# Macaron block on 8 cores: order of the first transposes and copies, and who makes the last chunk's y and the first two results

### What is the reference?

```python
x = x + 0.5 * ffn(layernorm(x))          # x: (4, 1024, 128)
x = x + attn(layernorm(x), wq, wk, wv, wg, wo)
x = x + 0.5 * ffn(layernorm(x))

def ffn(x):                               # a constant 128x128 matrix in effect
    y_freq = einsum('bnd,do->bno', fft(x), w_real + 1j * w_imag)
    return real(ifft(y_freq)) + bias

def attn(x):                              # 8 heads, key 16, value 32, retention
    q, k, v, g = x @ wq, x @ wk * 16 ** -0.5, x @ wv, x @ wg
    qk = einsum('bhik,bhjk->bhij', turned(q), turned(k)) * decay_mask
    qk = qk / clip(abs(qk.sum(-1)), 1.0)
    out = einsum('bhij,bhjd->bihd', qk, v)
    out = out * rsqrt(mean(out * out) + 1e-5)
    return (silu(g) * out).reshape(b, s, 256) @ wo
```

### What was edited?

- PE's order in front: first factor, second factor, transpose of own pair 0, half bias, transpose of own pair 1 (was: first factor, half bias, second factor, both transposes). ScalarE copies the first factor before its first root, and takes the half bias behind the second root. VectorE copies the second factor between its two own statistics (was: behind both inverses).
- The multiplication that gives y of chunk 3 moves from GpSimd to VectorE, ahead of the second residuals, with a semaphore of its own.
- The results of chunks 0 and 1 were one VectorE instruction each. They are now a ScalarE copy out of PSUM with the scale rs3, and a GpSimd addition of xb2. The stores wait on `s_res_early` for them.
- In the last stage PE does the transposes of y 3 ahead of those of x2 0 and 1, and out projection 3 ahead of last transform 0. ScalarE copies y 3 ahead of x2 0.

```diff
--- before.py
+++ after.py
@@ -78,6 +78,7 @@
         v_o = sb("v_o", [128, OWN, HEADS, VA])
         sg, og = sb("sg", [128, OWN, HEADS, VAL]), sb("o_gated", [128, OWN, HEADS, VAL])
         state = sb("state", [128, OWN, HEADS * VA])
+        res_s = sb("res_scaled", [128, 2, D])
         probs = sb("probs", [128, 2, QUAD, 2, 2, CHUNK])
         osq = sb("osq", [128, OWN, HEADS, VA])
         ms, root, rstd = (sb(n, [128, OWN, HEADS]) for n in ("ms", "root", "rstd"))
@@ -141,6 +142,7 @@
                              "kt_in_psum", "kt"))
         s_kp_ps, s_tcp, s_tsp, s_krp, s_ksum, s_ksum2, s_g_ps, s_g = (
             sem(n) for n in ("k_p_in_psum", "kp_cos", "kp_sin", "k_p", "k_sum", "k_sum2", "g_in_psum", "g"))
+        s_y_last, s_scaled, s_res_early = sem("y_last"), sem("f2_scaled"), sem("res_early")
         s_sc = [sem("scores0"), sem("scores1")]
         s_pr = [sem("probs0"), sem("probs1")]
         s_vg_ps, s_v, s_sg, s_st_ps, s_st, s_o = (
@@ -163,7 +165,10 @@
             sp.dma_start(tab_p[:], keys_pre).then_inc(s_tab_p, 16)
             sp.dma_start(wo[:], w_out).then_inc(s_wo_in, 16)
             for t in range(OWN):
-                sp.wait_ge(s_res, t + 1)
+                if t < 2:
+                    sp.wait_ge(s_res_early, t + 1)
+                else:
+                    sp.wait_ge(s_res, t - 1)
                 sp.dma_start(out[:, t, :], res[:, t, :]).then_inc(s_out, 16)
             sp.wait_ge(s_out, 16 * OWN)
 
@@ -266,6 +271,11 @@
                 pool.wait_ge(s_x2, t + 1)
                 pool.wait_ge(s_mu_b, t // 2 + 1)
                 tt(xb2[:, t, :], x2[:, t, :], mu_b[:, t, :], ALU.add).then_inc(s_xb2, 1)
+
+            def third_added(t):
+                pool.wait_ge(s_scaled, t + 1)
+                pool.wait_ge(s_xb2, t + 1)
+                tt(res[:, t, :], res_s[:, t, :], xb2[:, t, :], ALU.add).then_inc(s_res_early, 1)
 
             constants_set()
             centered(x_o, xm_o, bn_o, 0, s_xo0, s_bn1o, s_xmo)
@@ -290,10 +300,11 @@
             gated_scaled(0)
             gated_scaled(1)
             gated_scaled(2)
-            gated_scaled(3)
             third_biased(0)
             third_biased(1)
             third_biased(2)
+            third_added(0)
+            third_added(1)
             third_biased(3)
 
         @block.scalar
@@ -390,15 +401,20 @@
                 act.wait_ge(s_bn3, t)
                 activate(sd3[:, t:t + 1], bn3[:, t, 2:3], ACT.Sqrt, scale=1.0 / D, bias=eps_t[:]).then_inc(s_sd3, 1)
 
+            def third_scaled(t):
+                act.wait_ge(s_f2, t + 1)
+                act.wait_ge(s_rs3, 1)
+                activate(res_s[:, t, :], ps_y[t][:, F2], ACT.Copy, scale=rs3[:, t:t + 1]).then_inc(s_scaled, 1)
+
             def x2_transposed(t):
                 act.wait_ge(s_x2t_ps, t + 1)
                 copy(x2t[:, t, :], ps_y[t][:, X2T]).then_inc(s_x2t, 1)
 
+            first_copy()
             own_sd(0)
-            first_copy()
+            transposed(xt_o, ps_xto, 0, s_xto_ps, s_xto)
+            own_sd(1)
             half_bias()
-            own_sd(1)
-            transposed(xt_o, ps_xto, 0, s_xto_ps, s_xto)
             transposed(xt_o, ps_xto, 1, s_xto_ps, s_xto)
             matrix_centered()
             transposed(xt_p, ps_xtp, 0, s_xtp_ps, s_xtp)
@@ -438,12 +454,14 @@
             y_transposed(1)
             head_root(3)
             y_transposed(2)
+            y_transposed(3)
             x2_transposed(0)
             third_sd_pair()
-            y_transposed(3)
+            x2_transposed(1)
             third_sd(2)
-            x2_transposed(1)
+            third_scaled(0)
             x2_transposed(2)
+            third_scaled(1)
             x2_transposed(3)
             third_sd(3)
 
@@ -573,6 +591,14 @@
                 dve.wait_ge(s_sg, t + 1)
                 tt(og[:, t, :, :], heads(ps_o[t][:, OUT])[:, :, 0:VAL], sg[:, t, :, :], ALU.mult).then_inc(s_og, 1)
 
+            def last_scaled():
+                t = OWN - 1
+                dve.wait_ge(s_og, t + 1)
+                dve.wait_ge(s_rstd, t + 1)
+                tt(heads(y[:, t, :]), og[:, t, :, :],
+                   rstd[:, t, :].rearrange("p (h o) -> p h o", o=1).to_broadcast([128, HEADS, VAL]),
+                   ALU.mult).then_inc(s_y_last, 1)
+
             def second_residual(t):
                 dve.wait_ge(s_wo, t + 1)
                 tt(x2[:, t, :], ps_o[t][:, AFTER], x1_o[:, t, :], ALU.add).then_inc(s_x2, 1)
@@ -602,10 +628,10 @@
 
             negative()
             stats(x_o, bn_o, 0, s_xo0, 16, s_bn1o)
+            second_copy()
             stats(x_o, bn_o, 1, s_xo1, 16, s_bn1o)
             own_inverse(0)
             own_inverse(1)
-            second_copy()
             stats(x_p, bn_p, 0, s_xp0, 16, s_bn1p)
             stats(x_p, bn_p, 1, s_xp1, 16, s_bn1p)
             first_residual(ps_zo, rs_o, xhb_o, x1_o, 0, D + 1, s_rs1o, 1, s_zo, s_xhbo, s_x1o)
@@ -657,17 +683,16 @@
             head_sums(3)
             gated(3)
             head_inverse(3)
+            last_scaled()
             second_residual(0)
             second_residual(1)
             third_stats_pair()
             second_residual(2)
             third_stats(2)
             third_inverse_pair()
-            third_residual(0)
             third_inverse(2)
             second_residual(3)
             third_stats(3)
-            third_residual(1)
             third_residual(2)
             third_inverse(3)
             third_residual(3)
@@ -825,7 +850,10 @@
                 last.then_inc(s_o, 1)
 
             def y_transposed(t):
-                pe.wait_ge(s_y, t + 1)
+                if t < OWN - 1:
+                    pe.wait_ge(s_y, t + 1)
+                else:
+                    pe.wait_ge(s_y_last, 1)
                 for n in range(2):
                     last = transpose(ps_y[t][:, n * 128:(n + 1) * 128], y[:, t, n * 128:(n + 1) * 128], ident[:])
                 last.then_inc(s_yt_ps, 1)
@@ -849,9 +877,9 @@
 
             keep_warm(WARM, b[7])
             first_factor()
-            half_bias()
             second_factor()
             transposed(x_o, ps_xto, 0, s_xo0, 16, s_xto_ps)
+            half_bias()
             transposed(x_o, ps_xto, 1, s_xo1, 16, s_xto_ps)
             matrix_centered()
             transposed(x_p, ps_xtp, 0, s_xp0, 16, s_xtp_ps)
@@ -922,12 +950,12 @@
             out_projection(0)
             out_projection(1)
             out_projection(2)
+            y_transposed(3)
             x2_transposed(0)
             x2_transposed(1)
-            y_transposed(3)
+            out_projection(3)
             last_transform(0)
             x2_transposed(2)
-            out_projection(3)
             last_transform(1)
             last_transform(2)
             x2_transposed(3)
```

### Where does the old version spend its time?

One profiled execution on the slowest core, in us unless ns is written; L12 is line 12 of the kernel. 1 busy time (PEld: TensorE's weight loads), 2 busy tenths in 40 slices (PEclk: granted clock), 3 DMA queues, 4 the chain that ended last, 5 costly groups with the idle time before them and its releaser, 6 DMA issues.

```text
span 40.4 us, 1205 instructions; the slowest of 8 cores (39.2 to 40.4 us)
## 1 busy us (share of the span) xinstructions
PE 35.9 (89%) x431; PEld 27.4 (68%) x431; DVE 27.2 (67%) x78; ACT 19.5 (48%) x56; POOL 19.7 (49%) x43
## 2 busy tenths in 40 slices
PE   1999999999999999899996999999999999996400
PEld 1241897887945934689694879898989969683200
DVE  0000246919899999999987989985646478969600
ACT  0003919582332957995997213062535383663100
POOL 4830008999999779960099800000505325934000
PEclk9999999999999999999999999999999999999995
DMA  0379768989610000000000000000000000002140
GB/s 0 37 226 320 119 143 269 257 279 283 254 57 0 0 0 0 0 0 16 8 8 0 0 0 0 16 0 0 0 0 16 0 0 0 8 0 65 49 142 4
DMA packets 2454, 2.60 MB, mean 64 GB/s; under 512 B 400, under 2 KB 2064, under 8 KB 2448
## 3 DMA queue, kind: packets, MB, share of 16 engines
q1 hardware_dynamic: 1584, 1.59, 15.4%
q10 hardware_dynamic: 864, 0.93, 7.8%
HBM read 2.26 MB, written 0.26 MB: 62 GB/s over the span
## 4 chain that ended last, share of the span: by engine, by line
PE 38%; DVE 21%; issue 13%; DMA 11%; POOL 5%; ACT 3%; SPq 1%; DVEq 0%; POOLq 0%
DMA x_o<-x_own 11%; PE psum L817 8%; PE psum L837 5%; PE psum L823 5%; PE psum L848 4%; POOL kr_p L248 4%; DVE mu L492 3%; DVE x_p L481 3%; PE psum L778 3%; DVE bn_o L464 3%; PE psum L764 3%; DVE x_o L481 2%; DVE tc_o L507 2%; PE psum L727 2%; PE psum L830 2%
## 5 line engine op out<-in xcount | busy, mean ns | idle before, releaser
L261 POOL TENSOR_TENSOR y<-o_gated,rstd 128x256 f32<-128x256 f32 x4 | 2.5, 615 | 8.8 <-DVE rstd L569 8.8
L554 DVE TENSOR_TENSOR probs<-psum,causal 128x512 f32<-128x512 f32 x8 | 5.0, 683 | 0.5 <-PE psum L764 0.4
L817 PE MATMUL psum<-v_o,probs 128*64 128x33 f32 x128 | 4.5, 224 | 0.0
L682 PE MATMUL psum<-const-bfloat16-1.0 128*128 128x512 bf16 x8 | 3.6, 628 | 0.8 <-PEq L995 0.8
L817 PEld LDWEIGHTS psum<-v_o,probs 128*64 128x64 f32 x128 | 4.1, 138 | 0.1
L772 PE MATMUL psum<-wvg,x1t_o 128*128 128x512 f32 x8 | 3.8, 602 | 0.0
L202 POOL TENSOR_TENSOR xm_o<-x_o,bn_o 128x256 f32<-128x256 f32 x2 | 1.2, 614 | 3.8 <-DVE bn_o L464 3.8
L309 ACT ACT_TABLE_LOAD x1 | 1.3, 1283 | 3.7 <-issue 3.7
L456 DVE TENSOR_SCALAR neg_im<-front_im_t 128x128 f32<-128x128 f32 x1 | 0.2, 226 | 4.1 <-DMA front_im_t<-front_im 4.1
L823 PE MATMUL psum<-state,qcs 128*128 128x132 f32 x16 | 2.9, 302 | 0.0
L375 ACT ACTIVATE osq<-psum 128x264 f32<-128x264 f32 x4 | 1.6, 390 | 2.5 <-PE psum L823 2.5
(11 more groups left out here) (128 smaller groups left out, 91.3 us busy)
## 6 DMA issues: line engine op xcount, KB each, us to landing
tab_p<-keys_pre SPq DMA_DIRECT2D x1, 512.0 KB, 8.5
wvg<-w_vg SPq DMA_DIRECT2D x1, 256.0 KB, 6.6
cos_sin<-turns ACTq DMA_DIRECT2D x1, 256.0 KB, 8.9
out<-res SPq DMA_DIRECT2D x4, 64.0 KB, 1.7
wqk<-w_qk ACTq DMA_DIRECT2D x1, 192.0 KB, 6.8
front_im_t<-front_im ACTq DMA_DIRECT2D x1, 128.5 KB, 3.3
front_re_t<-front_re SPq DMA_DIRECT2D x1, 128.0 KB, 2.7
x_o<-x_own SPq DMA_DIRECT2D x1, 128.0 KB, 4.4
```

The lines of the kernel that those rows point to most:

```text
L261: tt(heads(y[:, t, :]), og[:, t, :, :], rstd[:, t, :].rearrange("p (h o) -> p h o", o=1).to_broadcast([128, HEADS, VAL]), ALU.mult).then_i ...
L554: tt(probs[:, pair, r, :, :, :], ps_sc[pair][r].rearrange("p (t f i) -> p t f i", t=2, f=2), causal[:].rearrange("p (o u i) -> p o u i", o ...
L682: mm(ps[:], bright[:, 0:128], bright, start=True, stop=True)
L817: mm(ps_o[t][i:i + QUERIES, h * VA:(h + 1) * VA], probs[:, pair, r, n, f, i:i + QUERIES], v_o[:, t, h, :], start=(h == 0), stop=True, skip ...
```

### What were the times without the change?

| | before |
|---|---|
| time, median of 3 runs | 42.1 us (41.85 to 42.21) |
| profiled execution: time, span of its slowest core | 42.12 us, 40.4 us |
| spans of cores 0 to 7 | 39.9, 39.8, 39.9, 39.3, 40.4, 40.1, 39.2, 40.1 us |
| PE matmul busy | 35.9 us (89%) |
| VectorE (DVE) busy | 27.2 us (67%) |
| ScalarE (ACT) busy | 19.5 us (48%) |
| GpSimd (POOL) busy | 19.7 us (49%) |
| chain that ended last | PE 38%, DVE 21%, issue 13%, DMA 11%, POOL 5%, ACT 3% |

### What was predicted before the run?

The prediction took the front and the last stage, both on the chain that ends last, as the bound: 42.1 - 0.3 (front) + 0.25 (last stage) = about 42.0 us, range 41.4 to 42.5.

### What happened to the run time?

Slower: a run takes 2.0% more time than it did.

| | before | after |
|---|---|---|
| time, median of 4 runs each | 42.05 us (41.85 to 42.21) | 42.81 us (42.78 to 42.93) |
| ratio after/before, 95% interval | | 1.0202 (1.0155 to 1.0249) |
| profiled execution: time, span of its slowest core | 42.12, 40.4 us (core 4) | 42.93, 41.2 us (core 7) |
| spans of cores 0 to 7 | 39.9, 39.8, 39.9, 39.3, 40.4, 40.1, 39.2, 40.1 | 40.9, 40.7, 40.3, 40.8, 40.5, 40.2, 41.0, 41.2 |

The kernel is slower by 0.76 us. What the experiments show is read mainly from their traces: the length of the last stage agrees in each of them on all eight cores within 0.02 us, while the front differs from core to core.

What follows compares the result with a forecast made beforehand.

Steps and rivals of the forecast that it cites:

- 0.3 us gained in front: Front: core 4 saves up to 0.9 us, core 7 becomes slowest, so the chip gains about 0.2 us, 0.3 with head start.
- 0.25 lost in the last stage: Last stage: the copy of x2 3 comes at 37.3 us against 37.02, put as 0.25 us lost.
- y 3's head start: Last stage: y of chunk 3 0.3 us sooner on VectorE, out projection 3 about 0.3 us earlier, not reaching the end.
- the delay of x2 3's copy: Last stage, ScalarE: x2 0 to 2 come 0.4 us later, two scaled copies go ahead; copy at 37.3 against 37.02 us.
- a head start of 0.15 us at mu: Front, VectorE: mu arrives 0.15 us earlier, slips between GpSimd's two table products, saving core 4 up to 0.9 us.
- The rival of the forecast: mu waits for GpSimd as before, scaled copies hold PE: 42.1 + 0.5 = 42.6 us; slower by over 1% had chance 0.24.

### Why was the prediction wrong?

The forecast was 42.0 us (its terms, 42.1 - 0.3 + 0.25, make 42.05): 0.3 us gained in front, 0.25 lost in the last stage. Measured were 42.81 us after 42.05, and both terms missed. The loss has two parts, one from each stretch.

**The main cause is the last stage, where the copy of x2 2 comes late and holds up x2 3.** (x2 t is the residual of chunk t behind the out projection; PE transposes it, ScalarE copies it, and PE's last transform uses the copy.) From the start of the last rstd, the reciprocal root mean square of chunk 3 on VectorE, to the start of the last result the traces show 4.95 us on every core in place of 4.46: 0.49 of the 0.76 us. With the front left as it was, this stretch took 4.95 us as well; the time was then 42.87 us, with a ratio of 1.0119 whose interval, 0.9957 to 1.028, is too wide to show the loss by itself. ScalarE's copy of x2 2 starts 3.04 us behind the rstd, against 2.42 before. PE stands at last transform 2 for it, and x2 3, ready at 2.97, is transposed only at 3.73. With that transpose moved ahead of last transform 2, and nothing else, the stretch took 4.64 us: 0.31 us back, the most of any one edit.

**What makes the copy of x2 2 late** is both PE's list and ScalarE's. With PE's order of before, PE transposed x2 2 early enough, but the first scaled copy stood ahead of it on ScalarE, the copy began at 2.89 and the stretch was 4.82 us: 0.13 back. Without scaled copies ScalarE waited for PE's transpose of x2 2, which stands behind out projection 3 and last transform 0, the copy began at 2.88 and the stretch was 4.80 us: 0.15 back. Both undone together, and the effect of y 3 on VectorE by itself, weren't run.

**That y 3's head start wouldn't reach the end** was right, and so was the place: out projection 3 starts 0.29 us sooner, and PE then stands at last transform 2, ahead of the transpose of x2 3.

**The size of that loss** was half of what came: 0.25 us forecast, 0.49 measured. The term that was too small is the delay of x2 3's copy. It was put at 37.3 us against 37.02 on the core read before, that is 3.84 us behind the last rstd; it started at 4.04. The forecast charged the delay to x2 of chunks 0 to 2 coming 0.4 us later and to two scaled copies of 0.27 us each on ScalarE. The traces show x2 0 later by 0.46 us but x2 2 by only 0.21, and scaled copies of 0.37 us. What the forecast left out is that PE's new order puts out projection 3 and last transform 0 ahead of x2 2's transpose, which came 2.57 us behind the rstd in place of 1.91.

**That VectorE would have a head start of 0.15 us at mu and slip in between GpSimd's two table products** was wrong. (mu is a small instruction on the chunk means, one for each token pair; the forecast meant the second, which took 1.02 us on core 4.) The residuals of the chunks before, ahead of it, start 5.11 us behind VectorE's first statistics on core 7 after, against 5.12 on core 4 before: a lead of 0.01 us. The matrix did come earlier, and on core 7 the first mu starts 0.36 us sooner after the first statistics. It then took 0.73 us in place of 0.38, beside GpSimd's half-bias addition xhb_p that started 0.01 us before it, so that everything behind it stands where it stood: the second mu starts 7.26 us behind the first statistics, 0.06 us behind the start of GpSimd's second table product, takes 1.02 us and ends at 8.28, against 8.29 before. VectorE is bound there to GpSimd, and GpSimd's own list didn't get earlier; both cores got their tokens late. Before, 2 of the 8 cores had a second mu of 1.01 us or more; after, 7 of 8. The Trainium skill, GPSIMD Engine Reference, section Specifications, says that GpSimd shares its SBUF interfaces with VectorE, with contention for VectorE instructions that have two SBUF inputs; the trace agrees, as mu reads two tensors from SBUF and stretched to 1.02 us, while the residuals that read one from PSUM took 0.61 us for two beside a running GpSimd instruction.

**That the front gains at all** was wrong, and this is the larger miss, 0.6 us between the forecast and the measured term: with the front part alone the kernel took 42.46 us, ratio 1.0069 (1.002 to 1.0119), 0.29 us slower. The forecast read the front of core 4, the slowest, and of core 7 only the one instruction for mu. Core 4's tokens land late (first statistics at 5.64), and on cores that get theirs so late the new order costs nothing. It named no price for the instructions behind the moved ones. On a core whose tokens land early, VectorE's copy of the second factor now stands ahead of the statistics of the second token pair and waits for PE: 1.52 us on core 6, whose span went from 39.2 to 41.0 us. The half bias, which GpSimd needs next, was moved behind ScalarE's second root, which waits for the same statistics. Either move can hold GpSimd: with the copy alone put back it waited up to 1.27 us for the half bias, on five cores, and with the half bias alone put back it waited 1.34 us on core 4 for the statistics. With both put back GpSimd's key table never began later than 6.87 us behind the first statistics, against up to 7.77 with the change. The time is that of the slowest of eight cores, and a core that was fast before became one of the slowest. In the profiled execution after, though, the very slowest is core 7, which lost nothing in front and had its tokens 0.47 us later than the slowest core before; that the front costs time rests on the run of the front part alone.

**The rival of the forecast** gave 42.6 us: mu waits as before, and the scaled copies hold PE for two of their lengths, 0.5 us. That mu gains nothing came true, and so did the size of the loss in the last stage, but the latter not by its cause, as taking the scaled copies away gave back only 0.15 us. What the rival lacked was the loss in front.

### What carries over to other kernels?

Read every core, not only the slowest, for a change in a stretch that depends on when inputs land: a reorder that is free on a late core can hold up an early one and make it the new slowest. In an in-order list, ask what stands behind a call that will now be late and is already ready; here two swapped calls on PE were worth 0.31 us of the last stage, more than taking both scaled copies off ScalarE (0.15 us). When two lists hold the same tile, putting one of them back returns little (0.13 and 0.15 us) and says little of the other. A head start counts only up to the next engine that did not get one.

### What the hardware did that I had not expected

PE's speed in front differs from core to core of one execution. The second factor's second product took 0.39 us for two passes on core 1 after the change, and 0.60 to 0.64 us on cores 0, 3, 6 and 7. On core 6 it was 0.39 us before and 0.63 us after:

```profile
5.20 0.39 PE L695 MATMUL psum<-front_re_t,neg_im 128*128 128x128 f32 x2
```

```profile
5.48 0.63 PE L720 MATMUL psum<-front_re_t,neg_im 128*128 128x128 f32 x2
```

From one product to the next it is 0.22 us in the first case and 0.43 us in the second, a factor of two, as between the two levels 1.2 and 2.4 GHz; yet the granted clock in the profile reads 1.00 for both stretches, and PE had been busy without a pause since 0.83 us in both. Of the eight cores, 1 ran this product slowly (0.6 us or more) before, and 4 after. The Trainium skill, TensorE: Matmul & The Clock Gate, section "What's actually happening", says that the number of matmuls at the lower clock changes between runs of the same kernel. The traces show such a difference between cores, 0.39 and 0.63 us for one product; between two executions of one kernel no trace here shows it. It matters because the new order hangs VectorE's second statistics on this product, and with them GpSimd's second centring, which on no core waited before. So part of the loss in front can be this scatter; how much of the 0.29 us it makes was not run.
